# Softmax rows of two heads, smaller chunks and one interleaved order in the first attention layer; gathers without a ring

### What does this kernel compute?

```python
def gat_conv(x, src, dst, W, a_s, a_d, b, heads, out_ch, concat):   # GAT1: 8 heads of 32, GAT2: 1 head of 64
    h = (x @ W).reshape(n, heads, out_ch)
    e = leaky_relu(einsum('nhc,hc->nh', h, a_s)[src] + einsum('nhc,hc->nh', h, a_d)[dst], 0.2)
    m = segment_max(e, dst, num_segments=n)
    ex = exp(e - m[dst])
    alpha = ex / (segment_sum(ex, dst, num_segments=n)[dst] + 1e-16)
    out = segment_sum(h[src] * alpha[:, :, None], dst, num_segments=n)
    return (out.reshape(n, heads * out_ch) if concat else out.mean(axis=1)) + b

def schnet(h, edge_feats, src, dst, ...):
    w = ssp(ssp(edge_feats @ We1.T + be1) @ We2.T + be2)
    out = ssp(segment_sum((h @ Wn.T + bn)[src] * w, dst, num_segments=n) @ Wc.T + bc)
    return out @ Wp.T + bp

def transformer_conv(x, ...):        # twice (T1, T2), 2 heads of 64
    alpha = einsum('ehc,ehc->eh', q[dst], k[src]) / sqrt(64)
    a = segment_softmax(alpha, dst)
    out = segment_sum(a[:, :, None] * v[src], dst, num_segments=n).mean(axis=1)
    return out + x @ ws + bs

def last_layer(x, w_low, w_high, ...):   # the last layer
    h_low = relu(segment_sum(w_low[:, None] * (x @ W_low)[src], dst, num_segments=n))
    h_high = relu(segment_sum(w_high[:, None] * (x @ W_high)[src], dst, num_segments=n))
    h_mlp = relu(x @ W_mlp)
    att = softmax(sigmoid(concat([h_low @ av_low, h_high @ av_high, h_mlp @ av_mlp])) @ att_vec / 3.0)
    return 3.0 * (att[:, 0:1] * h_low + att[:, 1:2] * h_high + att[:, 2:3] * h_mlp)
```

### What does the change do?

GAT1's softmax works on rows of two heads: four quarters of two heads each are laid on the partitions, so that a chunk of 4 groups (32 steps) fills 128 partitions with rows of 256 elements, where a chunk of 6 groups filled 48 partitions with rows of 1024. The leaky scores go to a buffer of their own in the order (head, step). The short scans over steps run once per quarter, and the factors that rescale sums between chunks are brought to one row by four small matmuls. `heads_by_chunk` is gone, and GAT1 uses the same order as the others. SchNet and the last layer gather straight into `xa`; the ring, the copies of the indices, ScalarE's copies in the last layer and the hardware loops are gone, and the loops end at 55 groups. The diff, cut to its core:

```diff
-HEAD_CHUNKS = [(lo, min(lo + 6, REAL)) for lo in range(0, REAL, 6)]
+HEAD_CHUNKS = [(lo, min(lo + 4, REAL)) for lo in range(0, REAL, 4)]
...
-        def pool_gathers(block, table, width, ring, gathered, free):
+        def pool_gathers(block, table, gathered):
             @block.gpsimd
             def _(pool):
-                staged = sem_take("staged")
-                def stage(slot, g):
-                    cols = src_i[:, g * G:(g + 1) * G] if isinstance(g, int) else src_i[:, bass.ds(g * G, G)]
-                    pool.tensor_copy(idx[:, slot, :], cols).then_inc(staged, 1)
-                def group(slot, g, more=True):
-                    if not isinstance(g, int) or g >= RING - 1:
-                        pool.wait_ge(free, g - (RING - 2))
-                    pool.wait_ge(staged, g + 1)
-                    if more:
-                        stage((slot + 1) % RING, g + 1)
+                for g in range(REAL):
+                    if g >= RING:
+                        pool.wait_ge(gathered[g % RING], 16 * G * (g // RING))
                     for j in range(G):
+                        n = g * G + j
                         pool.indirect_dma_start(
-                            out=ring[:, slot, j, :], out_offset=None, in_=table,
-                            in_offset=bass.IndirectOffsetOnAxis(ap=idx[:, slot, j:j + 1], axis=0),
-                        ).then_inc(gathered[slot], 16)
-                stage(0, 0)
-                for slot in range(RING):
-                    group(slot, slot)
-                with pool.Fori(1, NG // RING - 1) as r:
-                    for slot in range(RING):
-                        group(slot, r * RING + slot)
-                for slot in range(RING):
-                    group(slot, NG - RING + slot, more=slot + 1 < RING)
+                            out=xa[:, n, 0:D], out_offset=None, in_=table,
+                            in_offset=bass.IndirectOffsetOnAxis(ap=src_i[:, n:n + 1], axis=0),
+                        ).then_inc(gathered[g % RING], 16)
...
-                    @block.scalar
-                    def _(act):
-                        with act.Fori(0, NG // RING) as r:
-                            for slot in range(RING):
-                                act.wait_ge(gathered[slot], (r + 1) * (16 * G))
-                                nc.scalar.copy(xa[:, bass.ds((r * RING + slot) * G, G), 0:D], ring[:, slot, :, :]).then_inc(free, 1)
...
+                    for g in range(REAL):
...
+                        dve.wait_ge(gathered[g % RING], 16 * G * (g // RING + 1))
+                        V.tensor_tensor(messages[:, half, :].rearrange("p b (h x) -> p b h x", h=2),
+                                        xa[:, g * G:(g + 1) * G, 0:D].unsqueeze(2).to_broadcast([P, G, 2, D]),
+                                        weight[:, g * G:(g + 1) * G, :].unsqueeze(3).to_broadcast([P, G, 2, D]),
+                                        ALU.mult).then_inc(ready, 1)
+                    dve.wait_ge(done, REAL + 1)
                     take_sums(acc)
...
+            Q = 1 if two else 4
+            HS = H // Q
...
-            def heads_by_chunk():
-                queue = []
-                for g in range(REAL):
-                    n = -(-len(queue) // ([e for e in ends if e > g][0] - g))
-                    now, queue = queue[0:n], queue[n:]
-                    yield "scores", g
-                    for s in now:
-                        yield "messages", s
-                        yield "sums", (s, None)
-                    if g + 1 in ends:
-                        c = ends.index(g + 1)
-                        yield "bend", c
-                        for k in range(4):
-                            yield "softmax", (c, k)
-                        queue = list(range(*chunks[c]))
...
-                return interleaved() if two else heads_by_chunk()
...
+                        for q in range(Q):
+                            here = slice(q * n, (q + 1) * n)
+                            for k, at in enumerate((flag_f, flag_b)):
+                                sp.dma_start(at[here], flags_dram[k, lo:lo + n, :].unsqueeze(1).to_broadcast([n, HS, P])).then_inc(flags_in, 16)
+                            for k, at in enumerate((in_first, in_last)):
+                                sp.dma_start(at[here], flags_dram[k + 2, lo:lo + n, :]).then_inc(flags_in, 16)
...
                         if k == 0:
-                            for h in range(H):
-                                b, at = score_place(h)
-                                here = lo % (held * G)
-                                from_ = sc[:, lo:hi, h] if dot else xr[:, here:here + n, F + h]
-                                last = nc.tensor.transpose(ps[0:n, b, at:at + P], from_, ident[:, :])
+                            for h in range(HS):
+                                from_ = sc[:, lo:hi, h] if dot else leaky[:, h * m:(h + 1) * m]
+                                last = nc.tensor.transpose(ps[0:m, SOFT, h * P:(h + 1) * P], from_, ident[:, :])
                             last.then_inc(scores_out, 1)
...
+                            if Q > 1 and c:
+                                for q in range(Q):
+                                    last = nc.tensor.matmul(ps[0:1, 7, FACTOR + q:FACTOR + H:Q], ident[0:m, q * n:q * n + 1],
+                                                            row_factors[0:m], start=True, stop=True)
...
+                                part = part.rearrange("p s h -> p h s")
+                                V.scalar_tensor_tensor(out=leaky[:, 0:H * n].rearrange("p (h s) -> p h s", h=H), in0=part, scalar=0.2, in1=part,
+                                                       op0=ALU.mult, op1=ALU.max).then_inc(bent, 1)
...
                             dve.wait_ge(scores_in, c + 1)
-                            v[V.tensor_tensor_scan(flat(fwd, n), flat(flag_f, n), flat(scT, n), -BIG, ALU.add, ALU.max)]
-                            V.tensor_tensor_scan(flat(bwd, n)[:, ::-1], flat(flag_b, n)[:, ::-1], flat(fwd, n)[:, ::-1],
+                            v[V.tensor_tensor_scan(flat(fwd), flat(flag_f), flat(scT), -BIG, ALU.add, ALU.max)]
+                            V.tensor_tensor_scan(flat(bwd)[:, ::-1], flat(flag_b)[:, ::-1], flat(fwd)[:, ::-1],
                                                  -BIG, ALU.add, ALU.max).then_inc(scanned, 1)
...
                         if k == 2:
...
+                            for q in range(Q):
+                                V.tensor_tensor_scan(tail[:, q, 1:n + 1], rows[:, 0, lo:hi], tail[:, q, 1:n + 1],
+                                                     tail[:, q, 0:1], ALU.add, ALU.max)
+                                last = V.tensor_tensor_scan(head[:, q, 0:n][:, ::-1], rows[:, 2, lo:hi][:, ::-1], head[:, q, 0:n][:, ::-1],
+                                                            -BIG, ALU.add, ALU.max)
+                            v[last]
...
-                            for m, mask in enumerate((in_first, in_last)):
-                                if H == 8:
-                                    v[V.tensor_tensor(wide[0:n], all_heads(mask[0:n]), carry[0:n, m, :].unsqueeze(2).to_broadcast([n, H, P]), ALU.add)]
-                                    v[V.tensor_tensor(bwd[0:n], bwd[0:n], wide[0:n], ALU.max)]
-                                    continue
-                                for h in range(H):
-                                    last = V.scalar_tensor_tensor(out=bwd[0:n, h, :], in0=mask[0:n], scalar=carry[0:n, m, h:h + 1],
-                                                                  in1=bwd[0:n, h, :], op0=ALU.add, op1=ALU.max)
+                                v[V.tensor_scalar(is_last[0:m], flag_b[0:m, 0, :], 0.0, None, ALU.is_lt)]
+                                V.tensor_scalar(is_last[0:m, P - 1:P], ps[0:m, 7, CARRY + 2 * HS:CARRY + 2 * HS + 1], -0.5 * BIG, None, ALU.is_lt)
+                            for i, mask in enumerate((in_first, in_last)):
+                                for h in range(HS):
+                                    last = V.scalar_tensor_tensor(out=bwd[0:m, h, :], in0=mask[0:m], scalar=carry[0:m, i, h:h + 1],
+                                                                  in1=bwd[0:m, h, :], op0=ALU.add, op1=ALU.max)
                                 v[last]
...
+                                f, rows_of_f = (row_factors[0:m], m) if Q > 1 else (factor_of[c][:, 0:H], 1)
+                                V.tensor_tensor(f, carry[0:rows_of_f, 0, :], bwd[0:rows_of_f, :, 0], ALU.subtract)
+                            V.tensor_tensor(scT[0:m], scT[0:m], bwd[0:m], ALU.subtract).then_inc(centred, 1)
                             if not dot:
-                                V.tensor_tensor(fwd[0:n], bwd[0:n], all_heads(is_last[0:n]), ALU.mult).then_inc(top_ready, 1)
...
+                            if Q > 1 and c:
+                                last = V.tensor_copy(factor_of[c][:, 0:H], ps[0:1, 7, FACTOR:FACTOR + H])
```

(156 more changed lines are left out.)

80 lines of the change are left out of this document (16 added, 64 removed).

### Where does the old version spend its time?

The page is one execution under the profiler, slowest core; times in us unless marked ns, Lnnn a source line. Parts: engine busy times, 40 slices in busy tenths (PEclk is TensorE's granted clock), DMA queues, the critical chain, the costliest instruction groups (busy, mean ns, idle before and its releaser), DMA issues. The chain is left out here.

```text
span 4575.3 us, 46016 instructions
## 1 busy us (share of the span) xinstructions
PE 2664.7 (58%) x11719; PEld 2221.1 (49%) x11720; DVE 2075.8 (45%) x4362; ACT 1123.8 (25%) x1948; POOL 2678.6 (59%) x2781
## 2 busy tenths in 40 slices
PE   2556756642357774777776446776456775333334
PEld 1434545532356774566665445666446664333332
DVE  3157777774024445344442335674345673222224
ACT  0112112101211210788883011232012221000001
POOL 0277665400777770677772677770777752777770
PEclk7566667765555555555555667786667776555556
DMA  1345434302545551222221334552334541111110
GB/s 34 110 131 146 129 113 122 91 17 50 146 147 167 185 171 60 55 50 51 50 50 11 97 89 128 151 156 71 82 103 139 150 130 33 25 25 24 24 24 7
DMA packets 246768, 405.57 MB, mean 89 GB/s; under 512 B 86823, under 2 KB 140315, under 8 KB 246576
## 3 DMA queue, kind: packets, MB, share of 16 engines
q1 hardware_dynamic: 154544, 270.81, 18.1%
q0 software_dynamic: 92032, 132.48, 13.4%
HBM read 335.22 MB, written 67.84 MB: 88 GB/s over the span
## 5 line engine op out<-in xcount | busy, mean ns | idle before, releaser
L617 POOL DMA_INDIRECT x_all<-table,src_i x1760 | 1740.1, 989 | 1246.2 <-POOLq L142 611.4
L302 POOL DMA_INDIRECT arena<-table,idx x896 | 910.0, 1016 | 257.6 <-issue 240.0
L691 PE MATMUL ps<-arena 128*128 x3520 | 672.8, 347 | 355.7 <-DVE x_all L848 155.8
L691 PEld LDWEIGHTS ps<-arena 128*128 128x128 f32 x3520 | 639.2, 280 | 409.3 <-issue 407.8
L759 PE MATMUL ps<-x_all,arena 128*128 128x272 f32 (+1 forms) x1760 | 564.0, 492 | 168.7 <-DVE arena L945 81.0
L759 PEld LDWEIGHTS ps<-x_all,arena 128*128 128x128 f32 x1760 | 424.5, 300 | 285.8 <-DVE arena L945 97.5
L759 PE MATMUL ps<-work,arena 128*128 128x130 f32 x1760 | 381.0, 362 | 220.0 <-DVE x_all L996 195.6
L759 PEld LDWEIGHTS ps<-work,arena 128*128 128x128 f32 x1760 | 306.9, 246 | 282.1 <-DVE x_all L996 257.6
L363 PE MATMUL ps<-arena 128*128 128x128 f32 x896 | 208.5, 427 | 389.7 <-DVE arena L380 389.7
L363 PEld LDWEIGHTS ps<-arena 128*128 128x128 f32 x896 | 193.6, 328 | 405.9 <-issue 405.9
L996 DVE TENSOR_TENSOR arena<-arena,ps 128x272 f32 (+1 forms) x880 | 285.3, 330 | 169.7 <-PE ps L759 112.9
(11 more groups left out here) (275 smaller groups left out, 3238.6 us busy)
## 6 DMA issues: line engine op xcount, KB each, us to landing
arena<-dst_in_block SPq DMA_DIRECT2D x110, 512.0 KB
arena<-onehots_turned SPq DMA_DIRECT2D x110, 512.0 KB
arena<-onehots SPq DMA_DIRECT2D x110, 512.0 KB
x_all<-table,src_i POOLq DMA_INDIRECT x1760
onehots_turned<-arena SPq DMA_DIRECT2D x55, 512.0 KB, 4.3
onehots<-arena SPq DMA_DIRECT2D x55, 512.0 KB, 2.6
arena<-table,idx POOLq DMA_INDIRECT x896
arena<-ea_in SPq DMA_DIRECT2D x448, 32.0 KB
```

The source lines that it names most:

```text
L302: pool.indirect_dma_start(out=ring[:, slot, j, :], out_offset=None, in_=table, in_offset=bass.IndirectOffsetOnAxis(ap=idx[:, slot, j:j + 1 ...
L617: pool.indirect_dma_start(out=xr[:, n % (held * G), 0:width], out_offset=None, in_=table, in_offset=bass.IndirectOffsetOnAxis(ap=src_i[:, ...
L691: last = nc.tensor.matmul(at, ohT[:, g % SLOTS, j * P:(j + 1) * P], tab[:, bass.ds(blocks[j], 1), :].rearrange("p a f -> p (a f)"), start= ...
```

### How fast was the old version?

| what | value |
|---|---|
| time, median of 3 runs | 4584.77 us (4581.34 to 4587.12) |
| profiled execution | 4577.08 us, its span 4575.3 us |
| TensorE busy | 2664.7 us, 58% |
| VectorE busy | 2075.8 us, 45% |
| ScalarE busy | 1123.8 us, 25% |
| GpSimd busy | 2678.6 us, 59% |
| indirect DMAs of GAT1, GAT2, T1, T2 (1760) | 1740.1 us, 989 ns each |
| indirect DMAs of SchNet and the last layer (896) | 910.0 us, 1016 ns each |
| granted TensorE clock over the span | 0.62 |

### Faster or slower?

New time over old: 0.9717, so faster.

The kernel after takes 4452.86 us (median of 4 runs, 4447.23 to 4453.94) against 4583.06 us before (4573.2 to 4587.12), a ratio of 0.9717, 95% interval 0.9699 to 0.9734: 130 us less. The forecast was 4475 us.

The account below looks back on a forecast made before the run. It held VectorE to bound GAT1 and GpSimd to bound SchNet and the last layer; 77 + 15, about 90 us, in GAT1 plus 21 us in the other two, together about 110 us less, gave 4475 us, range 4415 to 4530.

Parts of the forecast that it names:

- Stage and engine: GAT1: VectorE sets the time there, and the change takes about 90 us off this stage.
- cheaper ends of a chunk: GAT1: 13 softmaxes at about 8 us of work and 2 us of waiting, 130 us against 207 us, 77 less.
- the one-hot made ahead: GAT1: building the one-hot ahead may gain a few tenths of a microsecond per group, some 15 us.
- Work per chunk: GAT1: some 8 us of VectorE work per chunk after the change, against about 15.5 us before.
- One group less in each: SchNet and the last layer, bound by GpSimd: each loses one of 56 groups, 10.4 + 10.7 = 21 us.
- ScalarE's copies and the ring were off the path: SchNet and the last layer: removing ScalarE's copies and the ring was credited with no gain.
- The index copies: SchNet and the last layer: staging copies leave GpSimd, but its gathers are spaced by their own issue, so nothing credited.
- The other side: GAT1: interleaved parts make engines wait, 14 chunks cost 115 us more, kernel about 4680 us; chance of slower 0.04.

### Why was the prediction right in its total, and where its steps were off?

- **The main cause.** GAT1 got about 106 us faster: with the direct gathers alone the kernel took 4559.4 us and with everything 4452.9 us, and in the traces GAT1 takes 839.3 us for 946.7. Two causes of this were run apart. Rows of two heads on 128 partitions, for rows of eight on 32, save 117 us in the old order (4628.2 to 4511.7 us) and 123 to 126 us in the interleaved one (961.9 to 839.3 us for GAT1 in the traces, 4579.3 to 4452.9 us for the kernel): VectorE's work between the first and last accumulation falls from 608 to 517 us. The interleaved order saves 59 us with the new rows (4511.7 to 4452.9 us) and 49 us with the old: with the new rows VectorE idles 137 us there for 208. Against them stand the chunks of 4 groups for 6, which alone cost 69 us (4559.4 to 4628.2 us), as there are 14 ends for 10. In one sum: +69 - 117 - 59 = -107 us.
- **Stage and engine: right.** The forecast held VectorE to be what sets GAT1's time, and put about 90 us of the gain there. The 745 us from the first to the last accumulation fell by 94 us, where 77 for cheaper ends of a chunk and 15 for the one-hot made ahead had been forecast.
- **That this sum came out is in part luck.** Among the 5th to the 48th group of sums, one without softmax work takes 10.4 us in the mean after (11 groups), where it took 10.1 before (36 groups); and 9.8 with the new rows in the old order; so nothing was gained there by making the one-hot during the sums, for which a few tenths of a microsecond a group had been forecast. But a whole chunk of 4 groups takes 48.7 us, only 7 us above four such groups, where 10 us an end had been forecast. The cheap ends made up for the missing 15 us. TensorE had waited 1.83 us for the one-hot ahead of a group; now the one-hot of 1.22 us stands between two accumulations, and TensorE waits there for the next scaled row, for instance 1.43 us. The waiting was moved, not taken away.
- **Left out: the earlier start.** With 4 groups to the first softmax and not 6, the first accumulation comes 75.9 us after GAT1's first gather, for 89.6 us before. These 14 us are most of what GAT1 gained over the forecast.
- **Work per chunk, a little low.** Eight microseconds of VectorE work per chunk were counted; its softmax instructions sum to 9.2 us per chunk (119.4 us for 13 chunks, between 260 and 900 us of the trace after).
- **SchNet and the last layer: right sum, wrong parts.** One group less in each had been priced at 10.4 + 10.7 = 21 us, and together they gained 26.2 - 5.8 = 20.4 us, which is luck. A gather takes 0.944 us when nothing holds it up, and what it takes beyond that can be summed. In SchNet the mean fell from 1.008 us (448 gathers) to 0.988 us (440), which is 29 us of holding up before and 19 after; with the dropped group, 10 us, and the index copies, 3 us, this is the 23 us, of the 26, by which the stretch of its gathers shrank (590.3 to 567.4 us). Which of the removed parts brought the 10 us was not run apart. In the last layer the mean rose from 1.023 to 1.068 us, which is 35 us before and 55 after, and the layer lost 6 us in spite of the dropped group. ScalarE's copy from the ring had delayed VectorE's two operations of 1.2 us by 0.8 us behind the landing. Without it they start in another phase to the gathers, and the one gather of a group that is held up takes 1.96 to 1.99 us for 1.5 to 1.6 us before, so that a group takes 11.0 us for 10.7. The forecast step that failed is "ScalarE's copies and the ring were off the path": the copies set when VectorE ran, and so what GpSimd ran into. With the one-hots held back until TensorE is done with the group before, and nothing else changed, the mean gather of the layer takes 1.034 us and the kernel 4429.65 us, 23 us less.
- **The index copies: nearly right.** No gain was credited for taking them off GpSimd. A copy took 0.20 us and the gather behind it started after 0.16 us more, where it otherwise starts 0.30 us after the one before; so a copy had cost 0.06 us a group and not 0.20, about 3 us in each of the two stages.
- **The other side** was that each of 14 interleaved ends would cost as much as one of the 10 before, 115 us more, and the kernel take about 4680 us. Even without the new rows the interleaved order took 4579.3 us, so the engines do not hold each other up in that way. The 115 us were also too many: they set all 14 ends against only 9 of the 10 before. With old rows and old order at 4 groups to a chunk, the stretch of the accumulations grew by 92 us (836.1 for 744.5), four ends of 23 us, and began 21 us earlier.

### What carries over to other kernels?

In these traces a row operation on VectorE is paid by the row's length and not by the partitions (1.206 us on 48x1024 and on 32x1024, 0.416 us on 128x256): before making its chunks larger or its order cleverer, lay independent heads on idle partitions, which here was worth twice as much as hiding the waits. Smaller chunks cost 69 us with the long rows, so weigh them together with what an end of a chunk costs; the new rows were not run with chunks of 6 groups, whose 48 steps in four quarters would need 192 partitions. When a copy "off the path" is removed, ask what it had delayed: GpSimd's gathers are held up by VectorE's long operations that run beside them. In the last layer two such operations back to back held up a gather in nearly every group, and kept apart they held it up less, 40 us in sum for 55.

### What did the runs show of the hardware?

- A gather (an indirect DMA issued by GpSimd) takes 0.94 us, and up to 2.0 us when VectorE runs one float32 operation on 128x1024 with both inputs in SBUF beside it: one that began at 4100.81 us, 0.07 us after such an operation, ended 0.82 us after that operation's end. One that began at 4115.77 us, 0.04 us after another, took its 0.94 us. The seven traces show what decides: all 121 gathers that began within 0.04 us of the start of such an operation took at most 0.95 us, and all 919 that began between 0.05 us after its start and 0.15 us before its end ended 0.81 to 0.84 us after its end. So a gather loses about what is left of the operation when it begins. Beside an operation on 128x520 with one input in PSUM none of 496 gathers was held up.
- The Trainium skill, page "SBUF — State Buffer", section "SBUF: two separate sides", tells of a port pair shared by VectorE and GpSimd that the first to start has for its whole instruction, also a VectorE operation with two SBUF inputs against a GpSimd operation that reads SBUF. The traces agree on which operations hold up a gather. They differ on the start, as a gather that begins up to 0.04 us after the operation is not held up, and there the measurement decides.
- Short instructions are not free: the eight row scans of a chunk take 0.25 and 0.19 us each for 32 elements on 2 partitions, about 1.8 us together, more than the two long scans of 256 elements on 128 partitions (0.69 us each). The quarters bought shorter rows with more instructions.
- TensorE's granted clock over GAT1's accumulation was 0.71 before and 0.75 after, with its busy share going from 65% to 73% of the stretch; in SchNet it was 0.50, the lower of the two levels (1.2 GHz), in both. No run separates what the higher clock gave from the rest.
